# Causal masks of the second attention layer: added by VectorE instead of by matmuls with the identity

**Profile.** The page is one execution under the profiler, slowest core; times in us unless marked ns, Lnnn a source line. Parts: engine busy times, 40 slices in busy tenths (PEclk is TensorE's granted clock), DMA queues, the critical chain, the costliest instruction groups (busy, mean ns, idle before and its releaser), DMA issues. The chain is left out here.

```text
span 2239.0 us, 41535 instructions
## 1 busy us (share of the span) xinstructions
PE 1986.0 (89%) x11758; PEld 1335.4 (60%) x11758; DVE 1446.4 (65%) x3099; ACT 1253.6 (56%) x2540; POOL 896.1 (40%) x905
## 2 busy tenths in 40 slices
PE   4987999999767659999828899999998999999898
PEld 1552333333245559999724477777754777777787
DVE  4796888888265669999537656566456455553443
ACT  0693677777633227777413477777434777773432
POOL 1340000000045447788245077777500666663300
PEclk7895999999977879999968999999999999999899
DMA  7953000000251148899522011121101011101000
GB/s 212 288 118 57 2 1 0 0 1 1 67 158 77 65 135 261 264 278 284 171 75 66 1 41 46 40 54 41 46 0 38 23 25 27 31 22 42 8 19 19
DMA packets 185939, 173.83 MB, mean 78 GB/s; under 512 B 19652, under 2 KB 170742, under 8 KB 184823
## 3 DMA queue, kind: packets, MB, share of 16 engines
q1 hardware_dynamic: 173750, 143.23, 23.0%
q0 software_dynamic: 10720, 29.44, 4.0%
q10 hardware_dynamic: 1376, 0.02, 0.0%
HBM read 96.15 MB, written 61.60 MB: 70 GB/s over the span
## 5 line engine op out<-in xcount | busy, mean ns | idle before, releaser
L2614 POOL TENSOR_TENSOR w_rest<-work,w_head 128x512 fp32r<-128x512 f32 (+3 forms) x384 | 394.9, 1040 | 230.0 <-ACT w_head L2571 224.8
L762 DVE TENSOR_REDUCE half_max<-m_ps 128x1 f32<-128x512 f32 x512 | 317.2, 682 | 58.8 <-PE m_ps L684 58.5
L2460 DVE TENSOR_REDUCE piece_max<-m_ps 128x1 f32<-128x512 f32 (+3 forms) x384 | 200.7, 548 | 204.1 <-PE m_ps L2387 161.7
L819 ACT ACTIVATE weights<-s_ps 128x512 f32<-128x512 f32 x512 | 266.2, 601 | 108.3 <-PE s_ps L702 108.3
L2567 ACT ACTIVATE work<-s_ps 128x512 f32<-128x512 f32 (+3 forms) x384 | 187.5, 488 | 100.4 <-PE s_ps L2415 95.2
L2571 ACT ACTIVATE w_head<-work 128x512 fp32r<-128x512 f32 (+3 forms) x384 | 201.4, 525 | 57.9 <-PE o_ps L2424 46.5
L684 PE MATMUL m_ps<-kT,qT 96*128 (+1 forms) x512 | 205.3, 403 | 7.7 <-DVE half_max L762 5.8
L702 PE MATMUL s_ps<-qT,kT 99*128 (+1 forms) x512 | 193.6, 385 | 9.5 <-DMA qT<-max_rows 5.0
L2424 PE MATMUL o_ps<-w_head,lat_head 128*128 128x512 f32 (+3 forms) x384 | 184.5, 481 | 1.7 <-POOL w_rest L2614 1.6
L859 POOL COPY v_now<-v 128x83 f32 (+1 forms) x64 | 16.0, 256 | 367.3 <-PE o_ps L714 362.0
L1067 POOL TENSOR_TENSOR gv_rest<-ex_wgv,gv_head 128x736 fp32r<-128x736 f32 x64 | 114.3, 1786 | 69.4 <-ACT gv_head L1164 69.4
(11 more groups left out here) (402 smaller groups left out, 5073.4 us busy)
## 6 DMA issues: line engine op xcount, KB each, us to landing
slots<-zero SPq DMA_DIRECT2D x8, 3456.0 KB, 27.2
rows<-slots SPq DMA_DIRECT2D x64, 256.0 KB, 3.3
slots<-ex_out SPq DMA_DIRECT2D x64, 256.0 KB, 3.0
ex_wgv<-in_L_ffn_wg_dram SPq DMA_DIRECT2D x72, 176.0 KB, 3.0
ex_wgv<-in_L_ffn_wv_dram SPq DMA_DIRECT2D x72, 176.0 KB, 3.3
ex_wo<-in_L_ffn_wo_dram SPq DMA_DIRECT2D x72, 128.0 KB, 3.1
oT<-work SPq DMA_DIRECT2D x64, 128.0 KB
w_down<-l_inverse SPq DMA_DIRECT2D x32, 256.0 KB
```

The source lines that it names most:

```text
L762: dve.tensor_reduce(half_max[:, u:u + 1], m_ps[:, BANK[u], :], AX.X, ALU.max).then_inc(max_done, 1)
L819: act.activation(w[:, s % 2 * 4 + j, :], s_ps[:, BANK[4 * s + j], :], ACT.Exp, scale=HD ** -0.5).then_inc(w_done, 1)
L2460: dve.tensor_reduce(piece_max[:, qt, k0 // 512:k0 // 512 + 1], m_ps[:, r % 2, 0:n], AX.X, ALU.max).then_inc(d["max_done"], 1)
L2614: pool.tensor_tensor(w_rest[:, s % 3, c0:512], w[:, s % 3, c0:512], w_head[:, s % 3, c0:512], ALU.subtract).then_inc(d["w_rest_done"], 1)
```

**Starting point.**

| | us |
|---|---|
| median of 3 timed runs | 2185.81 (2185.08 to 2190.92) |
| span of the profiled execution | 2239.0 |
| PE busy | 1986.0 (89%) |
| VectorE busy | 1446.4 (65%) |
| ScalarE busy | 1253.6 (56%) |
| POOL busy | 896.1 (40%) |

**Computes.**

```python
q_full = jnp.concatenate([q_abs, q_pe], axis=-1)
k_full = jnp.concatenate([ckv, k_pe[:, :, 0, :]], axis=-1)
scores = jnp.einsum('bqhd,bkd->bhqk', q_full, k_full) * sm_scale
causal = jnp.tril(jnp.ones((s, s), dtype=bool))
scores = jnp.where(causal[None, None], scores, jnp.finfo(scores.dtype).min)
attn = jax.nn.softmax(scores, axis=-1)
o_ckv = jnp.einsum('bhqk,bkr->bqhr', attn, ckv)
```

**Change tried.** The eight row masks of a head go: VectorE's `tensor_tensor_reduce` adds a mask from SBUF to the row and takes the maximum in one call, writing the sum to a scratch in `parted`. The eight score masks go: `place_shift` moves to VectorE, which subtracts the turned maxima from `mask_kq`, so that `shiftT` holds mask minus maximum; the identity times its diagonal block adds both, and `shift_rows` (now a row of +1) adds the maxima in the columns to the right. VectorE's loop of pairs is written out, and a LayerNorm behind batch 0 takes its scratch from `parted`.

```diff
+        mask = l.sb("mask_row", [P, 512], BF16)
+        masked = (parted[:, 64:256].bitcast(BF16), parted[:, 256:512].bitcast(BF16))
@@ PE, row_scores
-                    i = pe.matmul(m_ps[:, r % 2, 0:n], q_top[:, h, qt * P:(qt + 1) * P], keys[:, k0:k0 + n],
-                                  start=True, stop=not diagonal)
-                    if diagonal:
-                        i = pe.matmul(m_ps[:, r % 2, n - P:n], c.identb[:, :], c.mask_qk[:, :], start=False, stop=True)
-                    i.then_inc(d["m_done"], 1)
+                    pe.matmul(m_ps[:, r % 2, 0:n], q_top[:, h, qt * P:(qt + 1) * P], keys[:, k0:k0 + n],
+                              start=True, stop=True).then_inc(d["m_done"], 1)
@@ PE, scores
-                    if kt >= 4 * qh:
-                        pe.matmul(s_ps[:, u, c0:c0 + P], c.identb[:, :], c.mask_kq[:, :], start=False, stop=False)
                     if s == 0:
                         pe.wait_ge(d["sh_copied"], h + (h0 + 1))
-                    pe.matmul(s_ps[:, u, c0:512], c.shift_rows[:, :], shiftT[:, u_h, q0:qh * 512 + 512],
-                              start=False, stop=True).then_inc(d["s_done"], 1)
+                    if kt >= 4 * qh:
+                        i = pe.matmul(s_ps[:, u, c0:c0 + P], c.identb[:, :], shiftT[:, u_h, q0:q0 + P], start=False,
+                                      stop=c0 + P == 512)
+                        c0 += P
+                        q0 += P
+                    if c0 < 512:
+                        i = pe.matmul(s_ps[:, u, c0:512], c.shift_rows[:, :], shiftT[:, u_h, q0:qh * 512 + 512],
+                                      start=False, stop=True)
+                    i.then_inc(d["s_done"], 1)
@@ VectorE
+                    if k0 + n == (qt + 1) * P:
+                        before = (h + h0) * NR + (DIAGONAL[qt - 2] if qt >= 2 else DIAGONAL[qt - 2] - NR)
+                        if before >= 0:
+                            dve.wait_ge(d["max_done"], before + FREE_M + 1)
+                        dve.tensor_tensor_reduce(masked[qt % 2][:, 0:n], m_ps[:, r % 2, 0:n], mask[:, 512 - n:512], 1.0, -3e38,
+                                                 ALU.add, ALU.max, most).then_inc(d["max_done"], 1)
+                    else:
+                        dve.tensor_reduce(most, m_ps[:, r % 2, 0:n], AX.X, ALU.max).then_inc(d["max_done"], 1)
+                def place_shift(h, u):
+                    dve.wait_ge(d["shT_done"], h + (h0 + 1))
+                    dve.tensor_tensor(shiftT[:, u, :].rearrange("p (q n) -> p q n", q=TB),
+                                      c.mask_kq[:, :].unsqueeze(1).to_broadcast([P, TB, P]), t_ps[:, :, :], ALU.subtract
+                                      ).then_inc(d["sh_copied"], 1)
                     if ahead:
                         join(h + 1)
+                        place_shift(h + 1, 1 - u)
+                dve.memset(mask[:, 0:512 - P], 0.0).then_inc(d["preset"], 1)
+                dve.tensor_copy(mask[:, 512 - P:512], c.mask_qk[:, :]).then_inc(d["preset"], 1)
                 join(0)
+                place_shift(0, 0)
-                with dve.Fori(1, HP - 1) as pair:
+                for pair in range(1, HP - 1):
@@ ScalarE, head
-                        if ahead and s == 11:
-                            place_shift(h + 1, 1 - u)
```

More of the change, by code:

```diff
@@ L97, in layernorm_stats_in @@
 def layernorm_stats_in(block, l, m, name, x, mean_var, rstd, t0=0, t1=T, loaded=None, again=None,
[L98 to L103, removed]
+                       taken=None, spare=None):
+    if spare is None:
+        stats = taken[0] if taken is not None else l.sb(f"{name}_stats", [P, T, 6])
+        var_eps = l.sb(f"{name}_vareps", [P, 2, T])
+        std = l.sb(f"{name}_std", [P, 2, T])
+    else:
+        stats = spare[:, 0:6 * T].rearrange("p (t n) -> p t n", t=T)
+        var_eps = spare[:, 6 * T:8 * T].rearrange("p (n t) -> p n t", n=2)
+        std = spare[:, 8 * T:10 * T].rearrange("p (n t) -> p n t", n=2)
     d = sems(m, name, "stats_done aggr_done eps_added std_done rstd_done half_done var_done inv_done")
@@ L186, in _ @@
             dve.wait_ge(cleared, 1)
-            dve.memset(c.shift_rows[0:1, :], -1.0)
+            dve.memset(c.shift_rows[0:1, :], 1.0)
             dve.wait_ge(made, 1)
@@ L2293, in l1_attend @@
     NR = len(ROWS)
+    DIAGONAL = [r for r, (qt, k0, n) in enumerate(ROWS) if k0 + n == (qt + 1) * P]
     COLS = [(qh, kt, max(0, kt - 4 * qh) * P) for qh in range(2) for kt in range(4 * qh + 4)]
@@ L2381, in row_scores @@
                     qt, k0, n = ROWS[r]
-                    diagonal = k0 + n == (qt + 1) * P
                     pe.wait_ge(d["max_done"], (h + h0) * NR + (FREE_M + r - 1))
-                    i = pe.matmul(m_ps[:, r % 2, 0:n], q_top[:, h, qt * P:(qt + 1) * P], keys[:, k0:k0 + n],
-                                  start=True, stop=not diagonal)
-                    if diagonal:
-                        i = pe.matmul(m_ps[:, r % 2, n - P:n], c.identb[:, :], c.mask_qk[:, :], start=False, stop=True)
-                    i.then_inc(d["m_done"], 1)
+                    pe.matmul(m_ps[:, r % 2, 0:n], q_top[:, h, qt * P:(qt + 1) * P], keys[:, k0:k0 + n],
+                              start=True, stop=True).then_inc(d["m_done"], 1)
                 def turn_shift(h):
@@ L2458, in maximum @@
                     qt, k0, n = ROWS[r]
+                    most = piece_max[:, qt, k0 // 512:k0 // 512 + 1]
                     dve.wait_ge(d["m_done"], (h + h0) * NR + (r + 1))
-                    dve.tensor_reduce(piece_max[:, qt, k0 // 512:k0 // 512 + 1], m_ps[:, r % 2, 0:n], AX.X, ALU.max
-                                      ).then_inc(d["max_done"], 1)
+                    if k0 + n == (qt + 1) * P:
[4 more added lines that the diff above has]
+                                                 ALU.add, ALU.max, most).then_inc(d["max_done"], 1)
+                    else:
+                        dve.tensor_reduce(most, m_ps[:, r % 2, 0:n], AX.X, ALU.max).then_inc(d["max_done"], 1)
                 def join(h):
@@ L2536, in _ @@
                 dve.memset(piece_max[:, 0:4, 1], -3e38).then_inc(d["preset"], 1)
-                dve.wait_ge(d["preset"], b + 1)
+                dve.memset(mask[:, 0:512 - P], 0.0).then_inc(d["preset"], 1)
+                dve.tensor_copy(mask[:, 512 - P:512], c.mask_qk[:, :]).then_inc(d["preset"], 1)
+                dve.wait_ge(d["preset"], 3 * b + 3)
                 for r in range(NR):
@@ L2600, in _ @@
                     query_head(0, n)
-                place_shift(0, 0)
                 with act.Fori(0, HP - 1) as pair:
@@ L2641, in _ @@
                     dve.wait_ge(d["added"], T * TOPK)
-                layernorm_stats_in(block, l, m, "ln3b", x, mean_var, rstd, t0=TB, t1=T)
+                    dve.wait_ge(d["max_done"], (h0 + H1) * NR + FREE_M)
+                layernorm_stats_in(block, l, m, "ln3b", x, mean_var, rstd, t0=TB, t1=T, spare=parted[:, 2 * SUMS:2 * SUMS + 10 * T])
             banks = [m_ps[:, 0], m_ps[:, 1], s_ps[:, 0], s_ps[:, 1], s_ps[:, 2]]
```

**Predicted.** PE was taken to bound most of batch 1, with ScalarE, POOL and VectorE chains limiting other heads. Savings of 9.1 and 7.2 us less costs of 2.4 and 6.2 made 7.7 less: 2178 us timed, range 2167 to 2190.

**Outcome.** Change in run time: -0.81%.

After: 2169.27 us, median of four runs (2164.79 to 2171.69); before, on the same chip, 2187.64 (2185.08 to 2190.92). The ratio is 0.9919, 95% interval 0.9905 to 0.9934: 14 to 21 us less, where 8 less were forecast. The profiled execution of after took 2167.56 us with a span of 2165.9, like its timed runs.

A forecast was written before the change was run, and what follows sets the result against it.

The forecast's parts named there:

- the first rival: Both loops: PE is the bound nearly everywhere, so all 496 masks pay; 2168.5 us, chance 0.17.
- d: Extra time of each VectorE add-and-max over a plain maximum: 0.08 us taken, bounds 0.01 and 0.20.
- PE is what binds, and batch 1: Batch 1's loop: masks off PE give 0.76 us in odd heads, 0.325 in even heads 2 to 12; 9.1 in all.
- uncovered weight loads: PE, output products at c0 = 256, twice a head: shorter last matmul no longer covers the weight load, + 0.06 us each.
- only what follows row 9 counts: Batch 0's even heads 2 to 12: only masks from row 9 on save PE time, 0.27 us a head.
- the unrolling: VectorE's loop written out: register steps go, more code is fetched; counted 0, bounds - 1 to + 3 us.
- batch 0's odd heads: Heads 3 to 13: masks save 0.49 us each; four add-and-max in VectorE's gapless chain cost 0.32.
- Prologue: Ahead of each batch's loop: first scores 2.35 us later behind placing and k_rest; + 3.1 a batch, 6.2 in all.
- placing: Placing the shifts on VectorE: 1.2 us taken, between 1.02 and twice 0.691; hidden in the loops, not before them.
- The rows ahead of the turn: Prologue: new memset and copy + 0.3 us, eight d + 0.64, row masks - 0.2.
- The accumulator is not dear: Answers the rival that VectorE's accumulated output costs d = 0.20, as ScalarE's: 2184 us, no change told; chance 0.20.
- The slower rival: POOL holds up VectorE's two-operand maxima, mask in SBUF, d = 0.67: 2196 us; chance 0.12.

The follow-up runs named there:

- no_table: rests_first with ScalarE's loop over pairs of heads written out as well; 2158.22 us, ratio 0.9869.
- held_combine: The changed kernel with one combine in batch 0's even heads 2 to 12 also waiting for ScalarE's fifth w_head; 2172.90 us, ratio 0.9937.
- unroll_only: The kernel before, with only VectorE's loop over pairs of heads written out; 2182.08 us, ratio 0.9975.
- scores_only: The kernel before, with score masks in the shift placed by VectorE; row masks left on PE, VectorE's loop left rolled; 2179.07 us, ratio 0.9966.
- rows_only: The changed kernel with score masks as mask matmuls and shifts placed by ScalarE, as before; 2171.04 us, ratio 0.993.
- scale_late: rests_first with the normalise in odd heads moved from behind row maximum 5 to just ahead of placing the shifts; 2165.04 us, ratio 0.9898.
- rests_first: The changed kernel with each batch's first placing of the shifts moved behind k_rest and q_rest; 2164.74 us, ratio 0.99.
- both: The edits of no_table and scale_late together, on top of rests_first; 2154.47 us, ratio 0.9863.
- held_longer: As held_combine, with VectorE also rewriting 384 mask zeros ahead of the combine, so it starts behind w_rest's start; 2173.33 us, ratio 0.9915.

**Why the prediction was right and wrong.**

The stated range, 2167 to 2190, holds the result, but the forecast's own, 2175 to 2181, does not: it is there by the room that was left for the first rival, whose reason fell. That is luck; with the measured d of 0.01 the prediction's own sum still ends at 2175. The direction, the paths and batch 1 were worked out; batch 0's heads were not.

**Right: PE is what binds, and batch 1.** Odd heads gave 0.84 for 0.76 worked out; 16 x 0.053 = 0.84 is the masks alone, and the 0.12 that I took off for uncovered weight loads doesn't show. Even heads gave 0.39 for 0.325, with the wait for `w_rest` grown as said; no_table shows the table load behind it.

**Wrong, and most of the difference: batch 0's even heads ("only what follows row 9 counts").** Forecast -0.19, measured -1.0, 4.8 us over six heads. I read table load, fetch, landing, combine of 1.50 and row maximum 7 as one chain of fixed length, and priced the unrolling at 0. But the 1.50 was no duration of the work: the combine reads two operands in SBUF, and had started 0.06 us behind a POOL instruction. In the eleven traces 159 combines started while no `w_rest` ran, and took 0.47 to 0.49 us; 263 started inside one with a gap of over 0.3 us behind it, and ended 0.28 us behind its end (0.276 to 0.286 for nine in ten), however long that was. The other 106 started inside one that the next followed sooner, and ended at least 0.29 behind it, many only behind the next. The row of before says the same: 1412.54 + 1.28 + 0.28 = 1414.10, and it ended there. So the chain had an edge that 0.2 us would have crossed; with POOL's row shown beside the combine this could have been seen. The Trainium skill's page "SBUF — State Buffer" (section "SBUF: two separate sides") has the rule: the port pair of VectorE and GpSimd is a lock that the earlier instruction holds to its end, not a split; these traces agree (0.28 us behind POOL's end here, and in held_combine a `w_rest` of 1.84 instead of 1.29 us beside a VectorE row that won).

What moves the combine is shown for the register steps (unroll_only). In scores_only the row landed sooner after its fetch (3.25 us from the fetch's start to the combine, 3.78 before), as in after (3.1 us to landing, 3.4 to 3.6 before); why is open. A candidate is the transfer of the previous head's outputs, which SP issues 0.41 us behind the fetch in before and 0.13 in after; it wasn't tried alone, and the landing doesn't follow that distance over all runs (2.9 us at 0.27 in rows_only and scores_only, 3.5 at 0.32 in scale_late). The changed kernel with the loop left rolled wasn't run either; by the rows its combine would still have come ahead of `w_rest` (an estimate: 6.94 to the fetch + 3.19 + 0.36 = 10.49 us behind the turn, against 10.66).

**Wrong in size: batch 0's odd heads.** Forecast -0.17, measured -0.65. The stretch and its bound were right (scale_late). Mis-sized were d (4 x 0.08 forecast, 4 x 0.01 measured: 0.28 a head) and the combine (1.54 before, 1.39 now: it starts 0.17 us into `w_rest` instead of 0.02 and ends with it all the same, so 0.15 of VectorE's lateness costs nothing). 0.17 + 0.28 + 0.15 = 0.60. The mistake is that of the even heads: this chain too holds rows that are long because of POOL and not by their work. The normalise of 2.12 us starts 0.11 behind the start of two `w_rest` and ends 1.09 behind their end (1373.43); in scale_late it takes 1.50, with 0.41 of a `w_rest` left at its start, again 1.09.

**d.** What the prediction took from the Trainium skill ("VectorE: DVE Perf Modes", "Two Vector instructions with no wait between them"), that an accumulated output is a second instruction, holds (0.082 us each, 256 of them); the prediction's step from a row to its price did not, since a row that shares its start with the next costs nothing.

**Prologue.** Forecast + 2.35 for the first scores; measured + 1.82, because placing takes 0.69 and not 1.2 (below my bounds of 1.02 to 1.38: 1024 columns of 2-byte data, one operand in PSUM, as fast as 512 of 4 bytes). The rows ahead of the turn, + 0.75 forecast, took 7.73 for 7.90 from VectorE's first memset on; other executions of the same rows lie up to 0.5 higher. The lower clock was not in the sum at all; the turn-to-turn loss came to 1.9 and 2.2 for 1.6, but the six prologues with after's order and the four with before's (before, unroll_only: 19.53 to 20.39) differ by 1.4 on average, so within the scatter the forecast of this stretch holds.

**Rivals.** The accumulator is not dear, and POOL doesn't hold the add-and-max (681 ns for 683, its mask in SBUF): both fall. (The slower rival's sum left its eight d out of the prologues: with 0.67 they add 9 us to the 2196. It doesn't matter now.) "PE is the bound nearly everywhere" named 2168.5, close to the result, but for a reason that isn't so: profiling doesn't lengthen the chains, which stand in after's profile too, no longer than its timed runs, and are worth 8 us more when removed (rests_first to both, first to last turn).

**What to carry to other kernels.**

Before a long VectorE row is put down as the cost of its work, look at what POOL had begun just ahead of it, and how far the start lies from that edge: there 0.3 us decided over 0.87 of the row (held_combine, held_longer). Price a rolled loop's register steps where an instruction waits for a late arrival. In a prologue, order VectorE's work by what PE waits for first: the reorder that costs nothing gave 4.5 us here by the medians, 4.3 by the prologues.

**What was not expected of the hardware.**

- The combine, a VectorE instruction with two operands in SBUF, that starts inside POOL's `w_rest` ends 0.28 us after it; one that starts 0.11 ahead of it runs in 0.48 as if alone.
- VectorE subtracts 1024 bf16 columns, one operand broadcast from SBUF and one in PSUM, in 0.688 us.
- The accumulator read of 0.082 us begins together with the instruction behind it.
